# Five expert tiles planned from three batches' counts and run beside the last shared tiles, in a local-attention and mixture-of-experts kernel

## The chip, the cores and the metric

The kernel runs on one core of a Trainium2 chip. The metric is the device time of one execution in microseconds. The engines are PE (matmuls), DVE (VectorE), ACT (ScalarE), POOL (GpSimd) and SP (SyncE, which only issues DMAs here). Each has its own queue of instructions and goes through it in order; they wait for one another on semaphores that are written by hand.

## What is computed

Input x is 4 batches of 1024 tokens of 128 values, float32. The first half of the layer is pre-norm attention with 16 heads of 8 values, in which a token sees only itself and its two neighbours (around the end of the sequence). The second half normalizes again, sends each token through a shared feed-forward net (128 to 512 to 128, gelu) and through the best two of eight expert nets of the same shape, weighted by a softmax over the two logits, and adds all to x.

```
logits = xf @ router_w.T + router_b
sel_w, sel_idx = top_k(softmax(logits), 2);  sel_w = sel_w / sel_w.sum(-1)
shared_out = ffn(xf, shared_w1, shared_b1, shared_w2, shared_b2)
acc = sum over experts e of comb[:, e] * ffn(xf, w1[e], b1[e], w2[e], b2[e])
x = x + shared_out + acc
```

## The kernel before

**Attention**, batch by batch. `project` makes transposed x, q, k and v on PE; DVE multiplies q with the neighbouring k (`products`); PE sums by head (`score`); DVE and ACT make the softmax (`softmax_shift`, `exp_scores`, `softmax`, then the probabilities in two float32r parts, `probs_high` on ACT and `probs_low` on DVE). PE spreads them over the head's values (`spread_probs`), DVE multiplies v (`weigh`), PE applies Wo (`out_project`), DVE adds to x (`residual`). Then come the statistics (`stats2`), the inverse root (`scale2`, small dependent products on DVE), the normalized rows (`norm2_half`), their transposes (`transpose2` on PE, `transposed2` on ACT and DVE), the `router`, the choice of two experts (`choose`), and the place of each token in its expert's region (`rank` on PE, `place` on DVE). `place(c)` adds batch c's counts to `base`. The batches overlap: the order of the calls in each engine's program is written out by hand, and each engine waits in that order.

**Scatter.** POOL writes the 8192 chosen rows (each 128 values, a token number and an expert number, 520 bytes) to the DRAM tensor rows_by_expert, 16 indirect DMAs per batch (`scatter(c, ...)`, L508), after `rows_ready(c)`. Before it POOL made the low parts of the weights (L484) and the constants.

**Shared tiles.** 8 tiles of 512 tokens. For each, PE makes `shared_up` (12 matmuls), ACT the gelu into h_sb and h_hi, DVE h_lo (`shared_split`), PE `shared_down` (12 matmuls, L1319 to L1321), ACT adds the bias (`shared_out`), PE transposes back (`shared_back`, L1326), DVE adds to x (`shared_add`). Six of the eight tiles run ahead of the experts (`SH_BEFORE` is 6), two after them.

**Expert tiles.** 23 tiles of 512 rows. When all four batches are placed, DVE's `slot_tables` works out each tile's expert and first row, and `slot_biases` its biases. SP first stores a tile of padding behind each expert's last row and one more (`pad_rows`, nine stores, L411 and L413), then loads the weights of the first tiles, and waits for the pads and all four scatters before it loads any tile's rows (`load_rows`, L432). Tile i then goes through `slot_pe`, `slot_act`, `slot_dve` and `put_tile`: transposes of its rows (L1408), up (L1428 to L1430), gelu, split, down (L1441 to L1443), transposes back (L1414), four indirect DMAs on POOL that write the outputs by token (L591). `pipeline` runs it one tile ahead and two behind: step i transposes tile i+1, does up(i), the transposes back of tile i-2 and down(i-1).

**The end.** After the last two shared tiles ACT scales the first expert's output by gate1 (L822), DVE adds the second's by gate2 (L1195), POOL adds both, SP stores. The gates come from `gap`, the difference of the two best logits, by an exp on ACT (L804) and three operations on DVE (L1155 to L1157), ahead of the expert tiles. ACT needs its table changed for the exp and changed back for the gelu.

## Time and profile before

| | |
|---|---|
| median of 3 runs | 417.29 us (416.87 to 418.28) |
| the profiled execution, its own time | 417.02 us |
| its span, first to last instruction | 415.3 us |
| mean granted PE clock | 0.893 |
| busy, share of the span | PE 77%, DVE 65%, ACT 55%, POOL 54% |
| chain that ended last | PE 56%, DVE 18%, POOL 8%, issue 7%, DMA 4%, ACT 4% |

The span is what the profile shows; the time has another 1.7 us around it. Busy shares are means over stages with different limits: the attention to about 160, shared tiles to about 208, expert tiles from 213 to about 373, the last shared tiles and the sums after that. The granted clock is 1.00 at PE's full 2.4 GHz and 0.50 at 1.2 GHz.

### The profile page before, as it was taken

How to read it: one execution, taken by the hardware profiler on the slowest of the kernel's cores; microseconds unless marked ns; L12 is line 12 of the kernel's file. 1: busy time of each engine (PE TensorE's matmuls, PEld its weight loads, DVE VectorE, ACT ScalarE, POOL GpSimd, SP SyncE). 2: the span in 40 equal slices, each digit the busy share in tenths (PEclk: the TensorE clock that was granted, in tenths of full speed). 3: DMA queues.
4: the chain of work that ended last, by engine and by line, in shares of the span. 5: the costliest groups of instructions: out<-in, count | busy, mean ns of one | idle time of the engine just before them, and what ended most of it. 6: DMA issues, size and time to landing. Idle time of an engine off the chain costs nothing.

```text
span 415.3 us, 6084 instructions
## 1 busy us (share of the span) xinstructions
PE 319.7 (77%) x1528; PEld 245.1 (59%) x1528; DVE 270.6 (65%) x666; ACT 226.5 (55%) x421; POOL 223.2 (54%) x246
## 2 busy tenths in 40 slices
PE   2388989872488686999639999999999999768300
PEld 1233667631458484777438888888888888556200
DVE  2954678887558839879226676766667667426690
ACT  1175747331203502488347787877877878547640
POOL 2845234318777604778600166676676766765261
PEclk9998999995569869899668999999999999989855
DMA  6726392606141100139935787887878876200981
GB/s 173 216 51 192 99 316 55 228 0 254 53 184 47 51 2 19 54 91 173 250 84 161 232 259 230 244 246 225 259 222 238 253 242 209 80 0 2 308 248 51
DMA packets 50792, 65.35 MB, mean 157 GB/s; under 512 B 5692, under 2 KB 38975, under 8 KB 50768
## 3 DMA queue, kind: packets, MB, share of 16 engines
q1 hardware_dynamic: 44480, 54.14, 44.8%
q0 software_dynamic: 5568, 10.58, 9.1%
q10 hardware_dynamic: 720, 0.36, 0.5%
q8 instruction: 9, 0.15, 0.2%
q14 instruction: 15, 0.12, 0.1%
HBM read 43.71 MB, written 23.17 MB: 161 GB/s over the span
## 4 chain that ended last, share of the span: by engine, by line
PE 56%; DVE 18%; POOL 8%; issue 7%; DMA 4%; ACT 4%; DVEq 0%; POOLq 0%; SPq 0%; ACTq 0%
POOL rows_by_expert L508 8%; PE bank L1430 5%; PE bank L1429 5%; PE bank L1428 5%; PE bank L1443 5%; PE bank L1441 5%; PE bank L1442 5%; PE bank L1237 5%; PE bank L1257 4%; PE bank L1226 4%; DVE x_all L1195 3%; PE bank L1408 3%; PE bank L1414 3%; DMA x_all<-x 2%; DVE arena L879 2%
## 5 line engine op out<-in xcount | busy, mean ns | idle before, releaser
L591 POOL DMA_INDIRECT expert_outputs<-y_sb,y_row x92 | 93.8, 1019 | 68.9 <-ACT y_sb L775 45.4
L508 POOL DMA_INDIRECT rows_by_expert<-rows,pos x64 | 66.0, 1031 | 37.5 <-issue 19.1
L788 ACT ACTIVATE h_sb<-bank,b_tile 128x512 f32<-128x512 f32 x92 | 62.1, 703 | 32.3 <-PE bank L1443 31.1
L1179 DVE TENSOR_TENSOR h_lo<-h_sb,h_hi 128x512 fp32r<-128x512 f32 x92 | 63.3, 693 | 23.0 <-ACT h_hi L790 21.3
L1428 PE MATMUL bank<-work 128*128 128x512 f32 x92 | 38.7, 421 | 0.0
L1441 PE MATMUL bank<-h_hi,work 128*128 128x512 f32 x92 | 38.5, 418 | 0.0
L1430 PE MATMUL bank<-work 128*128 128x512 f32 x92 | 37.0, 402 | 0.0
L1429 PE MATMUL bank<-work 128*128 128x512 f32 x92 | 36.8, 400 | 0.0
L1443 PE MATMUL bank<-h_hi,work 128*128 128x512 f32 x92 | 36.7, 398 | 0.0
L1442 PE MATMUL bank<-h_lo,work 128*128 128x512 f32 x92 | 36.4, 396 | 0.0
L669 ACT ACTIVATE h_sb<-bank,sb_sb 128x512 f32<-128x512 f32 x32 | 21.9, 695 | 22.0 <-PE bank L1310 21.4
L790 ACT ACTIVATE h_hi<-bank,b_tile 128x512 fp32r<-128x512 f32 x46 | 31.9, 693 | 0.0
L1226 PE MATMUL bank<-arena,wcomb 128*128 128x512 f32 x48 | 27.2, 688 | 4.9 <-ACT arena L698 4.4
L1177 DVE CAST h_hi<-h_sb 128x512 fp32r<-128x512 f32 x46 | 19.7, 429 | 13.9 <-PE bank L1443 13.3
L1257 PE MATMUL bank<-attn_sb,arena 128*128 128x128 f32 x192 | 25.5, 295 | 3.7 <-DVE xt_lo L940 2.5
L1257 PEld LDWEIGHTS bank<-attn_sb,arena 128*128 128x128 f32 x192 | 24.8, 209 | 5.2 <-issue 3.2
L700 ACT ACTIVATE arena<-bank,bcomb 128x512 f32<-128x512 f32 x24 | 16.4, 686 | 19.5 <-PE bank L1226 19.5
L1170 DVE TENSOR_TENSOR work<-bank,work 128x512 fp32r<-128x512 f32 x23 | 15.9, 691 | 16.8 <-ACT work L770 16.8
L1237 PE MATMUL bank<-arena,score_mask 128*128 128x384 f32 x64 | 23.7, 523 | 2.0 <-DVE arena L879 2.0
L672 ACT ACTIVATE h_hi<-bank,sb_sb 128x512 fp32r<-128x512 f32 x28 | 19.5, 698 | 9.8 <-PE bank L1321 9.7
L890 DVE TENSOR_TENSOR arena<-bank,arena 128x384 f32<-128x384 f32 x32 | 16.6, 549 | 10.8 <-issue 7.5
L989 DVE TENSOR_TENSOR h_lo<-h_sb,h_hi 128x512 fp32r<-128x512 f32 x32 | 20.9, 687 | 2.5 <-ACT h_hi L672 2.4
(176 smaller groups left out, 727.2 us busy)
## 6 DMA issues: line engine op xcount, KB each, us to landing
work<-expert_weights SPq DMA_DIRECT2D x46, 512.0 KB, 4.5
expert_weights<-work SPq DMA_DIRECT2D x16, 512.0 KB, 3.2
xs<-rows_by_expert SPq DMA_DIRECT2D x23, 260.0 KB, 4.0
arena<-expert_outputs SPq DMA_DIRECT2D x6, 512.0 KB, 6.7
h_sb<-ew_t SPq DMA_DIRECT2D x10, 256.0 KB, 4.1
rows_by_expert<-pad_rows SPq DMA_DIRECT2D x9, 260.0 KB, 6.6
x_all<-x SPq DMA_DIRECT2D x4, 512.0 KB, 5.2
x_all<-bo POOLq DMA_DIRECT2D x4, 512.0 KB, 6.3
```

The source lines that it names most:

```text
L508: g.indirect_dma_start(xg[:, :], bass.IndirectOffsetOnAxis(ap=pos[:, c * TB + t:c * TB + t + 1], axis=0), rows[c % 2][:, t, :], None).then ...
L591: g.indirect_dma_start(yg[:, :], bass.IndirectOffsetOnAxis(ap=y_row[par][:, j:j + 1], axis=0), y_sb[par][:, j, :], None, bounds_check=last ...
L788: last = a.activation(h_sb[:, c, :], bank[c][:, :], ACT.Gelu_apprx_tanh, bias=bias)
L1179: v.tensor_tensor(h_lo[:, c, :], h_sb[:, c, :], h_hi[:, c, :].bitcast(fp32), ALU.subtract).then_inc(ph.h_lo, 1)
L1237: last = m.matmul(scores_at, score_mask[:, off:off + P], prod[:, :, grp * GT:(grp + 1) * GT], start=(grp == 0), stop=(grp == GROUPS - 1))
L1257: last = m.matmul(bank[5 + half][:, t * D:(t + 1) * D], weighted[half][:, n, t * P:(t + 1) * P], wo_sb, start=(n == 0), stop=(n == NEIGH - 1))
L1428: m.matmul(bank[c][:, :], w_hi, hi, start=True, stop=False)
L1429: m.matmul(bank[c][:, :], w_hi, lo, start=False, stop=False)
L1430: m.matmul(bank[c][:, :], w_lo, hi, start=False, stop=True).then_inc(ph.up, 1)
L1441: m.matmul(bank[DOWN][:, :], w_hi, h_hi[:, c, :], start=(c == 0), stop=False)
L1442: m.matmul(bank[DOWN][:, :], w_hi, h_lo[:, c, :], start=False, stop=False)
L1443: m.matmul(bank[DOWN][:, :], w_lo, h_hi[:, c, :], start=False, stop=(c == FC - 1))\
```

## The change

**Early tiles.** `EARLY` is 5. Once batch 2 is placed, `early_tables` (on DVE, behind `transposed2(3)`) counts each expert's full tiles in the first three batches (extra 0 instead of 511, so no partial tile) and takes the first five of them. `late_tables` works out the other 18 after `place(3)`, less the five. SP loads the first weights as soon as the early tables are there, then stores the pads, then waits only for the first three scatters; the fourth scatter, the pads and the late tables are waited for ahead of the rows of tile 5.

```diff
+EARLY = -(-(2 * (TOKENS - SEQ) - EXPERTS * (SLOT - 1)) // SLOT)
...
-            sp.wait_ge(pad_out, 16 * (EXPERTS + 1))
-            for c in range(BATCHES):
+            for c in range(BATCHES - 1):
                 sp.wait_ge(scattered[c], 16 * 2 * TB)
             load_rows(sp, 0, 0)
             load_rows(sp, 1, 1)
             load_rows(sp, 2, 0)
-            pipeline(sp, SLOT_TILES, 3, 0, load_tile, done=3)
+            for i in range(4):
+                if i == EARLY - 3:
+                    sp.wait_ge(tables, 2)
+                    sp.wait_ge(pad_out, 16 * (EXPERTS + 1))
+                    sp.wait_ge(scattered[BATCHES - 1], 16 * 2 * TB)
+                load_tile(sp, i, i % 2, i // 2)
+            steady(sp, 4, SLOT_TILES - 4, load_tile)
+            for i in range(SLOT_TILES - 3, SLOT_TILES):
+                load_tile(sp, i, i % 2, i // 2)
```
```diff
+            def early_tables():
+
+                tile_counts(0)
+                link(v.tensor_copy(ends[:, 0, 4:], n_int[:, :]))
+                running_sum()
+                link(v.tensor_scalar(used_ends[:, 1:], ends[:, 3, 4:], float(EARLY), None, ALU.min))
+                link(v.tensor_tensor(used[:, 0:EXPERTS], used_ends[:, 1:], used_ends[:, 0:EXPERTS], ALU.subtract))
+                link(v.tensor_tensor(used_step[:, :], used[:, 1:], used[:, 0:EXPERTS], ALU.subtract))
+                slot_tables(0, EARLY, used_ends[:, 1:], used[:, 0:EXPERTS], 0.0)
+
+            def late_tables():
+
+                tile_counts(SLOT - 1)
+                link(v.tensor_copy(n_tiles[:, :], n_int[:, :]))
+                link(v.tensor_tensor(ends[:, 0, 4:], n_tiles[:, :], used[:, 0:EXPERTS], ALU.subtract))
+                running_sum()
+                link(v.tensor_tensor(weight[:, :], ends[:, 0, 4:], used_step[:, :], ALU.subtract))
+                slot_tables(EARLY, SLOT_TILES - EARLY, ends[:, 3, 4:], weight[:, :], used[:, 0:1])
```

**Shared tiles 4 and 5 beside the first expert tiles.** The banks of the expert tiles are renumbered (up in 0, 1, 3, 4; rows transposed in 5; back in 6; down in 7).

```diff
-        TIN, DOWN, TOUT = 4, 5, 6
+        UP, TIN, TOUT, DOWN = (0, 1, 3, 4), 5, 6, 7
...
-            for i in range(2, SH_BEFORE):
-                if i + 1 < SH_BEFORE:
-                    shared_up(i + 1)
+            for i in range(2, SH_BEFORE - 1):
+                shared_up(i + 1)
                 shared_back(i - 1)
                 shared_down(i)
-            shared_back(SH_BEFORE - 1)
 
             def slot_pe(pe, i, par, half):
...
+            slot_pe(pe, -1, 1, -1)
+            shared_back(SH_BEFORE - 2)
+            shared_down(SH_BEFORE - 1)
+            slot_pe(pe, 0, 0, 0)
+            shared_back(SH_BEFORE - 1)
+            pipeline(pe, SLOT_TILES, 1, 2, slot_pe, done=2)
```
```diff
-            pipeline(dve, SLOT_TILES, 1, 2, slot_dve)
+            slot_dve(dve, -1, 1, -1)
+            shared_add(SH_BEFORE - 2)
+            shared_add(SH_BEFORE - 1)
+            pipeline(dve, SLOT_TILES, 1, 2, slot_dve, done=1)
```

ACT makes the first xs_hi between shared_gelu(5) and shared_out(5). The exp of the gap and the gates move behind the last shared tiles (with no change back to the gelu's table), and late_tables and the second half of the biases stand where slot_tables and slot_biases stood.

**Attention order, and POOL's.** On ACT, `transposed2(1)` moves behind `exp_scores(2)` and `probs_high(2)`. On PE, `score(3, ...)` moves ahead of `transpose2(1)`, and `rank(1)` behind `out_project(2, 1)`. POOL makes its constants before `scale1(0)`, and fills `pad_rows` before `scatter(2)` instead of before `scatter(3)`. DVE:

```diff
             products(3, 1)
+            softmax(2)
             scale2(1)
+            probs_low(2)
             norm2_half(1, 0)
             norm2_half(1, 1)
-            softmax(2)
+            weigh(2, 0, 1)
+            softmax_shift(3)
+            weigh(2, 2, 3)
             transposed2(1, 0)
             transposed2(1, 1)
-            probs_low(2)
-            weigh(2, 0, 1)
-            choose(1)
-            weigh(2, 2, 3)
-            place(1)
-            softmax_shift(3)
             weigh(2, 4, 5)
             softmax(3)
             weigh(2, 6, 7)
             residual(2, 0)
+            choose(1)
             probs_low(3)
             stats2(2, 0)
+            weigh(3, 0, 1)
             residual(2, 1)
-            weigh(3, 0, 1)
+            place(1)
             stats2(2, 1)
             weigh(3, 2, 3)
             scale2(2)
             norm2_half(2, 0)
             norm2_half(2, 1)
-            weigh(3, 4, 5, 6, 7)
+            weigh(3, 4, 5)
             shared_split(0, 0, 1)
+            weigh(3, 6, 7)
             transposed2(2, 0)
             transposed2(2, 1)
             residual(3, 0)
...
             transposed2(3, 0)
             transposed2(3, 1)
+            early_tables()
             shared_split(1, 0, 1)
```

DVE around the softmax of batch 2 and the norm of batch 1, before (rstd2 and mv2 belong to scale2 and norm2, soft and inv to the softmax, p_lo to probs_low, xt_lo to transposed2, L890 to weigh):

```order
L860 TENSOR_TENSOR soft<-bank2,top 128x384 [waits dve_step]
L879 TENSOR_TENSOR arena<-arena 128x3x512 [waits scores,halo_k]
L915 TENSOR_SCALAR neg_half<-mv2 128x8 [waits stat2]
L916 TENSOR_SCALAR rstd2<-mv2 128x8
...
L932 TENSOR_SCALAR rows1<-x_all,mv2,rstd2 128x128 [waits dve_step]
L932 TENSOR_SCALAR rows1<-x_all,mv2,rstd2 128x128 x7
L865 TENSOR_REDUCE inv<-soft 128x128 [waits exps]
L866 RECIPROCAL inv<-inv 128x128 [waits dve_step]
L867 TENSOR_TENSOR soft<-soft,inv 128x384 [waits dve_step]
L940 TENSOR_TENSOR xt_lo<-bank5,xt_hi 128x512 [waits xt_hi_done]
...
L873 TENSOR_TENSOR p_lo<-soft,p_hi 128x384 [waits probs_hi,probs]
L890 TENSOR_TENSOR arena<-bank3,arena 128x3x128 [waits y_ready,spread,halo_v]
```

The same place in the changed kernel (its line numbers are higher; L906 is weigh):

```order
L876 TENSOR_TENSOR soft<-bank2,top 128x384 [waits dve_step]
L895 TENSOR_TENSOR arena<-arena 128x3x512 [waits scores,halo_k]
L881 TENSOR_REDUCE inv<-soft 128x128 [waits exps]
L882 RECIPROCAL inv<-inv 128x128 [waits dve_step]
L883 TENSOR_TENSOR soft<-soft,inv 128x384 [waits dve_step]
L931 TENSOR_SCALAR neg_half<-mv2 128x8 [waits stat2]
L932 TENSOR_SCALAR rstd2<-mv2 128x8
...
L889 TENSOR_TENSOR p_lo<-soft,p_hi 128x384 [waits probs_hi,probs,dve_step]
L948 TENSOR_SCALAR rows1<-x_all,mv2,rstd2 128x128 x8
L906 TENSOR_TENSOR arena<-bank3,arena 128x3x128 [waits y_ready,spread,halo_v]
...
L875 TENSOR_REDUCE top<-bank2 128x128 [waits probs_lo,scores]
L876 TENSOR_TENSOR soft<-bank2,top 128x384 [waits dve_step]
```

The three softmax instructions now stand before scale2 and norm2 of batch 1, and softmax_shift(3) follows the first weigh of batch 2.

PE from the last matmul of shared tile 4's down, before:

```order
L1321 MATMUL bank6<-h_hi,sw 128x512
L1326 MATMUL bank6<-ident,yt0 128x128 [waits sh_yt]
...
L1319 MATMUL bank7<-h_hi,sw 128x512 [waits sh_h_lo,sh_y]
...
L1326 MATMUL bank7<-ident,yt1 128x128 [waits sh_yt]
...
L1408 MATMUL bank4<-ident,xs0 128x128 [waits ex_rows_in0]
...
L1408 MATMUL bank4<-ident,xs1 128x128 [waits ex_xs_lo,ex_rows_in1]
...
L1428 MATMUL bank0<-work 128x512 [waits ex_xs_lo,ex_w1_in0]
```

And in the changed kernel, where L1455 are the transposes of expert rows, L1376 shared_back, L1369 shared_down and L1478 the experts' up:

```order
L1371 MATMUL bank6<-h_hi,sw 128x512
L1455 MATMUL bank5<-ident,xs0 128x128 [waits ex_rows_in0]
...
L1376 MATMUL bank6<-ident,yt0 128x128 [waits sh_yt]
...
L1369 MATMUL bank7<-h_hi,sw 128x512 [waits sh_h_lo,sh_y]
...
L1455 MATMUL bank5<-ident,xs1 128x128 [waits ex_xs_lo,ex_rows_in1]
...
L1478 MATMUL bank0<-work 128x512 [waits sh_gelu,ex_xs_lo,ex_w1_in0]
...
L1376 MATMUL bank7<-ident,yt1 128x128 [waits sh_yt]
...
L1455 MATMUL bank5<-ident,xs0 128x128 [waits ex_xs_lo,ex_rows_in0]
...
L1478 MATMUL bank0<-work 128x512 [waits ex_gelu,ex_xs_lo,ex_w1_in1]
```

The transposes of tile 0, with their wait for its rows, now stand ahead of shared_back(4) and shared_down(5), and up(0) ahead of shared_back(5).

SP where the first rows are loaded, before:

```order
L410 TENSOR_LOAD pad_at [waits pad_ready,ends_known]
...
L411 DMA rows_by_expert<-pad_rows 128x4x130
L413 DMA rows_by_expert<-pad_rows 128x4x130
L421 TENSOR_LOAD slot_w [waits w_out3,w_out2,w_out4,w_out1,w_out5,w_out0,tables]
...
L423 DMA work<-expert_weights 128x1024
...
L431 TENSOR_LOAD slot_row [waits scattered2,scattered1,scattered3,scattered0,pad_out]
...
L432 DMA xs0<-rows_by_expert 128x4x130
L431 TENSOR_LOAD slot_row
```

And in the changed kernel:

```order
L419 TENSOR_LOAD slot_w [waits w_out3,w_out2,w_out4,w_out1,w_out5,w_out0,tables]
...
L421 DMA work<-expert_weights 128x1024
...
L447 TENSOR_LOAD pad_at [waits pad_ready,ends_known]
...
L448 DMA rows_by_expert<-pad_rows 128x4x130
L450 DMA rows_by_expert<-pad_rows 128x4x130
L429 TENSOR_LOAD slot_row [waits scattered2,scattered1,scattered0]
...
L430 DMA xs0<-rows_by_expert 128x4x130
L429 TENSOR_LOAD slot_row
```

The first weights stand ahead of the pads, and the loads of rows right behind them with neither pad_out nor scattered3 in their wait.

## Rows read from the trace of the kernel before

**Rows 1.** The profile page: its 40 slices, and its row of the expert split on DVE
```profile
PEclk9998999995569869899668999999999999989855
...
L1170 DVE TENSOR_TENSOR work<-bank,work 128x512 fp32r<-128x512 f32 x23 | 15.9, 691 | 16.8 <-ACT work L770 16.8
```

**Rows 2.** The chain that ended last, where the shared part ends (start, us, what)
```profile
205.00 4.33 DMA rows_by_expert<-rows,pos
210.13 2.87 DMA xs<-rows_by_expert
213.04 1.13 PE bank L1408 x4
```

**Rows 3.** Timeline of PE, 195 to 228 (start, us; idle before, releaser)
```profile
197.52 0.39 PE L1321 MATMUL bank<-h_hi,sw 128*128 128x512 f32 x1
200.67 1.12 PE L1326 MATMUL bank<-ident,yt 128*128 128x128 f32 x4 [2.77 <-ACT yt L680]
...
206.28 0.61 PE L1321 MATMUL bank<-h_hi,sw 128*128 128x512 f32 x1
...
221.46 0.48 PE L1428 MATMUL bank<-work 128*128 128x512 f32 x1
...
226.79 0.39 PE L1443 MATMUL bank<-h_hi,work 128*128 128x512 f32 x1
```

**Rows 4.** Timeline of POOL, where the scatter of batch 2 begins
```profile
160.72 0.99 POOL L508 DMA_INDIRECT rows_by_expert<-rows,pos  x1 [17.21 <-DVE pos L978]
```

**Rows 5.** Busy time: PE, PEld, DVE, ACT, POOL; PEclk; DMA share; GB/s
```profile
100.00:110.00 10.00, 5.50 (x25) 4.79 (x24) 4.17 (x8) 3.69 (x7) 7.76 (x8) 0.50 0.27 94
110.00:120.00 10.00, 5.66 (x29) 3.94 (x28) 7.28 (x23) 0.00 (x0) 8.16 (x9) 0.50 0.17 56
```

**Rows 6.** Timeline of POOL, 0 to 62
```profile
8.98 1.68 POOL L491 TENSOR_TENSOR rstd<-rstd,half_neg 128x8 f32<-128x8 f32 x1
...
17.92 0.14 POOL L541 MEMSET ends<- 128x48 f32 x1
```

**Rows 7.** Timeline of DVE, 0 to 36
```profile
12.38 4.64 DVE L851 TENSOR_SCALAR arena<-x_all,mv,rstd 128x128 f32<-128x128 f32 x8
```

**Rows 8.** Timeline of DVE in the attention, 84 to 165
```profile
92.31 1.27 DVE L921 TENSOR_TENSOR square<-rstd 128x8 f32<-128x8 f32 x1
...
97.67 0.17 DVE L921 TENSOR_TENSOR square<-rstd 128x8 f32<-128x8 f32 x1
...
118.48 2.99 DVE L974 TENSOR_TENSOR sel<-sel,slot_at 128x64 f32<-128x64 f32 x1
...
139.52 2.14 DVE L932 TENSOR_SCALAR rows<-x_all,mv,rstd 128x128 f32<-128x128 f32 x8
```

**Rows 9.** Timeline of PE in the attention, 84 to 165
```profile
146.55 5.46 PE L1257 MATMUL bank<-attn_sb,arena 128*128 128x128 f32 x24 [2.54 <-DVE xt_lo L940]
```

**Rows 10.** Timeline of DVE, 165 to 232: choose(3), expert_ends, first and last of slot_tables
```profile
171.40 0.23 DVE L949 TENSOR_TENSOR lg<-bank,rb_bc 128x64 f32<-128x64 f32 x1 [1.41 <-PE bank L1280]
...
177.39 0.17 DVE L1000 CAST pad_at<-base 128x8 int32<-128x8 f32 x1
...
183.08 0.15 DVE L1006 TENSOR_TENSOR n_tiles<-base,region_start 128x8 f32<-128x8 f32 x1
...
187.33 0.18 DVE L1025 TENSOR_SCALAR slot_w<-slot_expert 128x23 int32<-128x23 f32 x1
```

**Rows 11.** Timeline of SyncE's DMA issues, 84 to 232
```profile
183.74 9.72 SPq L411 DMA_DIRECT2D rows_by_expert<-pad_rows  x8
193.50 0.51 SPq L413 DMA_DIRECT2D rows_by_expert<-pad_rows  x1
```

**Rows 12.** DMA issues of 193 to 198 (engine, op, count, KB each, us to landing)
```profile
rows_by_expert<-pad_rows SPq DMA_DIRECT2D x2, 260.0 KB, 10.1
```

**Rows 13.** Timeline of ACT, 165 to 232
```profile
207.63 1.28 ACT L804 ACT_TABLE_LOAD   x1
```

**Rows 14.** Timeline of DVE, the last of the three gate operations
```profile
209.79 0.19 DVE L1157 TENSOR_TENSOR gate<-gate,gap 128x32 f32<-128x32 f32 x1
```

148 lines of the change are left out of this document (85 added, 63 removed).

## The prediction

> **What bounds the kernel now.** I read the page first, then the chain, then the timeline of each engine around the places the chain names. The page's granted clock has two low stretches, one in the attention (slices 10 to 12, and 15) and one ahead of the expert tiles (slices 20 and 21) [rows 1]. The chain shows why the second is there: it leaves the matmuls and runs through GpSimd's scatter. The last scattered rows land at 209.33, the first rows of an expert tile are loaded at 210.13 and land at 213.0, and only then does PE start [rows 2]. PE has run out of shared tiles by then. After the down matmuls of shared tile 4 (end 197.9) it waits 2.77 us for ACT, then runs shared tile 5's at half speed (0.61 to 0.63 us apiece where full speed gives 0.39), and the down matmuls of expert tile 0 end at 227.2 [rows 3]. So 197.9 to 227.2, 29.3 us, is the stretch to watch. From there the tiles follow each other at full clock up to slice 35 [rows 1], and the change leaves their work as it is. GpSimd is the reason for the late rows, and its own reason is the attention: scatter(2) started at 160.72 after 17.21 us of waiting for place(2) on DVE [rows 4]. DVE in turn was busy 4.17 and 7.28 of 10 us in 100:110 and 110:120, at a PE clock of 0.50 [rows 5]: there it is the order of the work, not its amount, that binds.
>
> **The change part by part.** I keep the times of before as the axis. S is by how much everything moves up to the end of shared_down(4).
>
> Start. GpSimd's constants occupied 10.66 (the end of scale1(0)) to 18.06, 7.4 us [rows 6]. Moved ahead of scale1(0) they begin at about 1.7, when GpSimd otherwise waits for x, and end at about 9.4 with the two new memsets; the two instructions of scale1(0) end by 11.5. norm1_first needs them at 12.38, when it begins anyway, so nothing is late. It took 4.64 us for eight instructions beside the constants [rows 7], where eight of the same shape take 2.14 in norm2 [rows 8]: at most 2.5 is gained. scale1(1)'s power, 1.68 us as scale1(0)'s [rows 6], now falls into it and may take that much back: at least 0.8. I take -1.5. The Trainium skill (SBUF — State Buffer, Who interferes with whom) says that GpSimd and such a VectorE operation shut each other out for a whole instruction; by it the gain would be 0.8, for the power would block all but the first of the eight.
>
> Attention. Before, DVE made scale2(1) and norm2(1) before softmax(2), and ACT made transposed2(1) before exp(2). scale2's first products took 1.27 us each beside GpSimd's weight splits [rows 8], against 0.17 when alone. Now softmax(2) goes first, the scores of batch 3 run on PE at about 90.5, where PE has nothing else to do, instead of behind rank(1), and choose(1) and place(1) sit behind most of batch 2. Walking DVE's and PE's new order with the durations of before: softmax(2) ends at 97, probs_low(2) 100.2, norm2(1) 102.3, router(1) 112.5, weigh(2,6..7) 121.5, choose(1) 126, place(1) 130.5, norm2(2) 137.5 (before 141.7 [rows 8]), out_project(3,0) starts at 141.5 (before 146.55 [rows 9]). That is -5. The walk also leaves out the 2.99 us that place(1)'s product took beside GpSimd [rows 8]. Bounds: -7.5 if the clock is full at out_project(3,0), which took 5.46 us at half [rows 9]; 0 if its waits fill the 8.6 idle microseconds of [rows 5] again. place(1) is 8 us later and scatter(1) with it, 131 to 151.5 for sixteen issues of 1.28 us; the 17.21 us that GpSimd waited [rows 4] covers that, so scatter(2) starts with place(2), at about 155. Without that cover, every microsecond would fall on scatter(2).
>
> New tables. early_tables is 19 small dependent instructions on DVE, after transposed2(3). The 17 of slot_tables took from 183.08 to 187.51, 4.4 us [rows 10]; I take 4.3. Behind it in DVE's queue wait split(1,0..1) and choose(3), and PE's rank(3) and shared_down(1) wait for choose(3). DVE had 1.41 us of waiting right before choose(3) [rows 10], which absorbs part: +2.9. late_tables and the two slot_biases come where DVE has slack between the splits of PE-bound shared tiles, as slot_tables did: 0; with no slack they would cost 1 us more than before.
> PE then stands idle some 3 us at rank(3), about as long as the 2.77 us after which it ran at half speed [rows 3]. Twelve down matmuls at half clock cost 2.3 us more; full clock 0. I take +1.2.
> S = -1.5 - 5 + 2.9 + 1.2 = -2.4.
>
> The expert tiles' start. On PE the order is now: transposes(0), back(4), down(5), transposes(1), up(0), back(5), transposes(2), up(1), down(0). The wait for ACT after down(4) stays, 2.8, with transposes(0) inside it; back(4) and down(5) at half clock 6.2 (200.67 to 206.89 [rows 3]); three groups of twelve full-speed matmuls, (227.18 - 221.46)/2 = 2.86 each [rows 3], 8.5; two groups of transposes 1.0; back(5) 0.5. After it DVE must make shared_add(5) and then xs_lo(1), for which transposes(2) wait, two instructions of 0.69 [rows 1] and a small one: 1.6. With 0.7 for rows that come late (next part) this is 21.3 instead of 29.3: -8.0. Behind the waiting transposes(0) stand all of these on PE, so what they wait is lost in full.
>
> When do rows(0) come? They need scatter(0) to scatter(2) alone, landed by about 180. But SyncE loads them after the nine pad stores. The ends were known at 177.56 [rows 10], while the pads began at 183.74 and took 10.3 us to issue [rows 11], having waited for the memsets of pad_rows; these now come before scatter(2). With choose(3) 3.6 earlier (-1.5 - 5 + 2.9) the pads issue from 174 to 184.3 and rows(0) at 184.6. The last two pads landed 10.1 us after their issue [rows 12], 19.9 after the first; the last one thus lands near 194, and rows(0) between 189 and 197. PE wants them at 195.5 and ACT's wait hides them to 197.6. Late by 0 to 3; I take 0.7.
> The expert outputs: put_tile(0) stands behind scatter(3) on GpSimd, which is through at about 198; tile 0's output comes after 218. Covered. Weights(0) and (1) are now loaded near 165, and the late rows are wanted only for tile 5, after scatter(3) has landed. The wider bank renumbering adds waits that end long before: 0.
>
> Tail. exp of the gap and the gates now follow the last shared tile. A table load is 1.28 us [rows 13] and the exp 0.2, then DVE's three gate operations, 0.8 with their gaps, the last being [rows 14]. ACT is done with shared_out(7) 1.5 us before DVE begins the sums, so of 2.4 us about 1.0 shows: +1.0 (0.7 to 1.5).
>
> Sum: -2.4 - 8.0 + 1.0 = -9.4. The profiled execution took 417.02 with a span of 415.3; 417.0 - 9.4 = **407.6**. The median before is 417.29, 0.3 above, within the spread of its runs, and I leave that out.
>
> **Rivals.**
> All the good ends (chance 0.17): start -2.5, attention -7.5, no half clock, no late rows. S = -7.1, stretch -8.7: 417.0 - 14.8 = 402.2. For it: the half clock of [rows 5] lies where PE waits, and the new order fills some of these waits. Against: it needs every one.
> The attention order gives nothing (0.15): its waits only change places, for one PE and one DVE serve both batches. S = +2.6, time 412.6.
> Rows late behind the pads, in part (0.07): rows(0) at 200 to 206. For it: the last two pads took 10.1 us to land though they were issued one right behind the other [rows 11, 12], so the transfers queue. Each microsecond beyond 197.6 costs one: 410 to 416.
> The same, slower than before (0.04): from the landing of rows(0) to the end of down(0) are 0.6 + 6.2 + 0.5 + 8.5 + 0.5 + 1.6 = 18 us, so the early tiles only pay while rows(0) land before 227.2 - 1.0 - 18 = 208.2. If pads, scatter(3) and row loads drag each other out until the 213.0 of before [rows 2], the time is 417.0 + 4.8 = 421.8, since shared tile 5 now stands behind them on PE where it used to fill the wait. Against it: the pads would have to take twice the 19.9 us.
> The Trainium skill (DMA: Bandwidth & Descriptors, Queues, rings and completion order) has it that each DMA engine takes a ring's descriptors in order; by it rows(0) can't overtake the last pad and land at 195 to 197, the late end of what I took from [rows 11, 12], and the time is 407 to 408.5.
> No change (0.02): gains and losses cancel between these.
> That the early tiles are not found can't be: 6144 rows of three batches in eight experts leave at least five full tiles of 512.
>
> **How the numbers follow.** The forecast (0.55) covers 404.5 to 411. Adding most of the first two rivals gives 402 to 413 for 8 in 10; the forecast's own range stands inside it, and late rows and no change are left out. About 0.3% is what a measurement can tell here. Faster 0.94 (0.55 + 0.17 + 0.15 + 0.07), same 0.02, slower 0.04.
>
> **What would show it.** Right: norm1_first's eight instructions in 2.2 to 4 us; norm2(2) ending 4 to 6 us earlier; scatter(2) starting at 152 to 156 with scatter(1) close before it; 3 us of PE idle at rank(3); the first transposes of expert rows at 194 to 199 with at most 2 us waited for DMA; down(0) ending at 215 to 219 instead of 227.2; the tile pace unchanged; a table load between shared_out(7) and the scaling. Wrong: out_project(3,0) no earlier than 145, PE waiting for xs after 200, or a slower tile pace because GpSimd, behind with scatter(3), holds y_sb.

## The result, and the profile after

| | before | changed |
|---|---|---|
| median | 417.78 us (4 runs) | 401.8 us (4 runs, 398.07 to 402.82) |
| ratio to before | | 0.9599, 95% interval 0.9527 to 0.967 |
| profiled execution | 417.02, span 415.3, clock 0.893 | 402.82, span 401.1, clock 0.913 |

The kernel is 4% faster. The forecast was 407.6 with a range of 402 to 413: right side, but the median lies 0.2 below the range. Profile against profile, 14.2 us were gained where 9.4 were forecast; by the medians it is 16.0. The ratios, here and below, leave out runs more than 1.5% above the fastest of the same kernel (two of c3's six and two of d4's six, and none elsewhere).

The slices of the page (as in [rows 1]; a slice is now 10.03 us):

```profile
PEclk9998999999579688989999999999999999889755
```

The low clock ahead of the expert tiles is gone (slices 20 and 21 of before). The one in the attention is shorter, and at the end of the expert tiles two slices now stand below 9 (35 and 36) where before had one. PE's timeline over the start of the expert tiles, to be held against [rows 3]:

```profile
192.76 0.39 PE L1371 MATMUL bank<-h_hi,sw 128*128 128x512 f32 x1
194.39 0.66 PE L1455 MATMUL bank<-ident,xs 128*128 128x128 f32 x4 [1.24 <-DMA xs<-rows_by_expert]
195.91 0.66 PE L1376 MATMUL bank<-ident,yt 128*128 128x128 f32 x4 [0.87 <-ACT yt L693]
...
198.95 0.39 PE L1371 MATMUL bank<-h_hi,sw 128*128 128x512 f32 x1
199.18 0.60 PE L1455 MATMUL bank<-ident,xs 128*128 128x128 f32 x4
...
202.39 0.60 PE L1376 MATMUL bank<-ident,yt 128*128 128x128 f32 x4
204.59 0.63 PE L1455 MATMUL bank<-ident,xs 128*128 128x128 f32 x4 [1.61 <-DVE work L1210]
...
210.32 0.40 PE L1495 MATMUL bank<-h_hi,work 128*128 128x512 f32 x1
```

The last down matmul of shared tile 4 ends at 193.15 (before 197.91), the last one of expert tile 0 at 210.72 (before 227.18). The stretch is 17.6 us for 29.3. PE's wait for ACT behind shared tile 4 still leads to back(4) 2.76 us after the down matmuls, but now the transposes of tile 0 stand in it. shared_down(5) behind it takes 0.39 or 0.40 us a matmul but for the first, not 0.61 to 0.63 as in the kernel before [rows 3].

The queues behind it: SyncE's issues, then DVE around choose(3) and POOL where the scatters start, to be held against [rows 11], [rows 10] and [rows 4]:

```profile
164.89 2.61 SPq L421 DMA_DIRECT2D work<-expert_weights  x3
172.40 9.82 SPq L448 DMA_DIRECT2D rows_by_expert<-pad_rows  x8
182.26 0.56 SPq L450 DMA_DIRECT2D rows_by_expert<-pad_rows  x1
183.93 13.50 SPq L430 DMA_DIRECT2D xs<-rows_by_expert  x3
```

```profile
159.88 0.16 DVE L1020 TENSOR_TENSOR n_tiles<-base,region_start 128x8 f32<-128x8 f32 x1
...
163.71 0.17 DVE L1047 TENSOR_SCALAR slot_w<-slot_expert 128x5 int32<-128x5 f32 x1
...
165.38 0.22 DVE L965 TENSOR_TENSOR lg<-bank,rb_bc 128x64 f32<-128x64 f32 x1
...
171.46 0.17 DVE L1016 CAST pad_at<-base 128x8 int32<-128x8 f32 x1
```

```profile
127.25 0.98 POOL L521 DMA_INDIRECT rows_by_expert<-rows,pos  x1 [7.30 <-DVE pos L994]
...
151.88 0.99 POOL L521 DMA_INDIRECT rows_by_expert<-rows,pos  x1 [3.24 <-DVE pos L994]
```

choose(3) starts at 165.38 (before 171.40), the pads at 172.40 (183.74), scatter(2) at 151.88 (160.72), with 3.24 us of waiting for place(2) where it was 17.21. The first rows are issued at 183.93, behind the pads; PE has them at 194.39.

With the two profiles the 14.2 us come apart like this (minus is a gain; places as in the prediction):

| stretch | forecast | measured | from |
|---|---|---|---|
| start, to the end of norm2(0) | -1.5 | -1.9 | 66.27 to 64.34 |
| attention, to the end of place(2) | -5 | -6.9 | 159.91 to 151.09, less the 1.9 |
| new tables, choose(2) to choose(3) | +2.9 | +2.9 | 17.56 to 20.41 long |
| choose(3) to the end of down(4) | +1.2 | +1.3 | 26.51 to 27.77 long |
| start of the expert tiles | -8.0 | -11.7 | 29.27 to 17.57 long |
| expert tiles, down(0) to the last | 0 | +1.2 | 144.80 to 146.03 long |
| the end, from the last down | +1.0 | +1.0 | 43.3 to 44.35 long |
| sum | -9.4 | -14.2 | |

The rounded terms add up to 14.1; the 14.2 is the difference of the two executions.

### The profile page after: what moved, and what is told of

Read it like the earlier page. It is cut to its first block, busy times and chain, and to the rows that moved or that the text cites. A ratio compares the mean times of both kernels' runs of the same rounds, so it can differ in the third digit from the quotient of the medians.

```text
span 401.1 us, 6116 instructions
## 1 busy us (share of the span) xinstructions
PE 318.2 (79%) x1528; PEld 245.3 (61%) x1528; DVE 264.9 (66%) x689; ACT 224.2 (56%) x419; POOL 224.2 (56%) x248
## 4 chain that ended last, share of the span: by engine, by line
PE 46%; DVE 10%; ACT 5%; issue 3%; DVEq 0%; POOLq 0%; ACTq 0%
PE bank L1480 5%; PE bank L1478 5%; PE bank L1479 5%; PE bank L1495 5%; PE bank L1494 5%; PE bank L1493 5%; DVE x_all L1244 4%; PE bank L1461 3%; PE bank L1455 2%; PE bank L1306 1%; ACT h_hi L685 1%; PE bank L1369 1%; PE bank L1370 1%; PE bank L1371 1%; ACT h_sb L682 1%
## 5 line engine op out<-in xcount | busy, mean ns | idle before, releaser
L521 POOL DMA_INDIRECT rows_by_expert<-rows,pos x64 | 66.9, 1045 | 29.3 <-issue 18.2
L1478 PE MATMUL bank<-work 128*128 128x512 f32 x92 | 38.5, 418 | 0.0
L682 ACT ACTIVATE h_sb<-bank,sb_sb 128x512 f32<-128x512 f32 x32 | 21.8, 694 | 24.2 <-PE bank L1359 21.4
L1306 PEld LDWEIGHTS bank<-attn_sb,arena 128*128 128x128 f32 x192 | 27.0, 224 | 3.7 <-DVE arena L906 3.3
L1306 PE MATMUL bank<-attn_sb,arena 128*128 128x128 f32 x192 | 27.5, 310 | 2.2 <-DVE xt_lo L956 1.4
L685 ACT ACTIVATE h_hi<-bank,sb_sb 128x512 fp32r<-128x512 f32 x28 | 19.4, 695 | 12.6 <-PE bank L1371 12.5
L906 DVE TENSOR_TENSOR arena<-bank,arena 128x384 f32<-128x384 f32 x32 | 16.5, 550 | 13.1 <-issue 8.3
L1286 PE MATMUL bank<-arena,score_mask 128*128 128x384 f32 x64 | 21.7, 488 | 2.0 <-DVE arena L895 2.0
```

Source lines behind the costliest of these rows:

```text
L521: g.indirect_dma_start(xg[:, :], bass.IndirectOffsetOnAxis(ap=pos[:, c * TB + t:c * TB + t + 1], axis=0), rows[c % 2][:, t, :], None).then ...
L1306: last = m.matmul(bank[5 + half][:, t * D:(t + 1) * D], weighted[half][:, n, t * P:(t + 1) * P], wo_sb, start=(n == 0), stop=(n == NEIGH - 1))
L1478: m.matmul(to, w_hi, hi, start=True, stop=False)
```

## The experiments

Each kernel was run 5 to 10 times beside runs of the kernel before on the same chip, and ratios are to those. Kernels with the same letter share them (a1 to a4, b1 to b4, c1 to c4, d1 to d4) and compare best with each other. The changed kernel itself was run once more as the base, a1.

> The changed kernel itself once more, unchanged, as the base of the comparisons with it. Its four runs so far gave 398.1 to 402.8 us at mean clocks of 0.930 to 0.911. Theory (the granted clock differs from run to run, not the order of the work): again a spread of some 4 us, and the runs with the higher mean clock are the shorter ones, about 2 us for each 0.01. Rival (something else varies, a DMA or a wait): the times do not go with the clock.

401.96 us, ratio 0.9649 (0.962 to 0.9679), with runs from 400.03 to 403.21. Six runs at clocks of 0.904 to 0.922 do not line up well: 400.03 has the highest clock (0.922), but 402.08 has 0.904 and 403.21 has 0.914. The shortest run does have the highest clock, but the order of the others does not follow the clock, so something else varies too.

**The start of the expert tiles.**

```diff
-            slot_pe(pe, -1, 1, -1)
             shared_back(SH_BEFORE - 2)
             shared_down(SH_BEFORE - 1)
+            slot_pe(pe, -1, 1, -1)
```


> PE makes shared_back(4) and shared_down(5) before the transposes of expert tile 0. PE's wait for ACT behind the down matmuls of shared tile 4 is then one piece of about 2.8 us again, with nothing in it. Theory (the two short waits kept PE's clock up): down(5) runs at half clock as before the change, 0.61 to 0.63 us apiece for 0.39, +2.4 us, and the split of the rows of tile 0 is covered by nothing, +2.0: 4.4 us over the changed kernel, near 406. Rival (the clock is high there whatever PE does): down(5) at full clock and only the +2.0, near 404. Second rival (the ACT wait covered all): no difference.

403.45 us, ratio 0.969 (0.9659 to 0.972), 1.5 us over a1 in the medians. PE:

```profile
188.65 0.39 PE L1371 MATMUL bank<-h_hi,sw 128*128 128x512 f32 x1
191.79 0.66 PE L1376 MATMUL bank<-ident,yt 128*128 128x128 f32 x4 [2.76 <-ACT yt L693]
...
193.07 0.63 PE L1369 MATMUL bank<-h_hi,sw 128*128 128x512 f32 x1
...
196.41 0.40 PE L1371 MATMUL bank<-h_hi,sw 128*128 128x512 f32 x1
196.65 0.60 PE L1455 MATMUL bank<-ident,xs 128*128 128x128 f32 x4
198.75 0.63 PE L1455 MATMUL bank<-ident,xs 128*128 128x128 f32 x4 [1.50 <-DVE work L1210]
```

Nothing stands in the wait, it is 2.76 us in one piece, and seven of the twelve matmuls of down(5) run at 0.63 us. The wait of 1.50 for xs_lo is the uncovered split. From the end of down(4) (189.04) to the end of down(0) (210.32) it is 21.3 us, in a1 192.24 to 209.80, 17.6: 3.7 more, where 4.4 was expected. Of the 3.7, 1.6 are the clock (back(4) and down(5) take 5.0 us for 3.4) and 2.1 the uncovered split. That this is also the 21.3 of the forecast is chance: the forecast had all of down(5) at half clock and no uncovered split. By the medians a2 is only 1.5 slower (1.7 by the ratios), which is nearer to the rival (full clock, near 404) than to the theory (near 406).

And an unbroken wait is not followed by the half clock every time. Here is PE in b3 (described below), which has no early tiles and the order of before at this place; L1327 is shared_back(4) and L1320 to L1322 are shared_down(5):

```profile
187.81 0.66 PE L1327 MATMUL bank<-ident,yt 128*128 128x128 f32 x4 [2.77 <-ACT yt L680]
188.22 0.47 PE L1320 MATMUL bank<-h_hi,sw 128*128 128x512 f32 x1
...
190.84 0.39 PE L1322 MATMUL bank<-h_hi,sw 128*128 128x512 f32 x1
```

The wait is 2.77 us in one piece and all of down(5) runs at full clock. It does so in b2 too, behind 2.76 us, and in b1 behind 2.87 us of waiting for rows(0). So of five unbroken waits of 2.76 to 2.87 us two were followed by the half clock (before, a2) and three were not (b1, b2, b3). Of the four waits with the transposes inside or ahead of them (the changed kernel, a1, c1, d4) none was. That the transposes kept the clock up is therefore not shown. That the level behind such a wait differs from execution to execution, as it does in the attention (below), is a rival that these runs leave standing. What the level costs is shown: back(4) and down(5) take 3.4 us at full clock, 5.0 in a2 and 6.2 before.

```diff
-            for c in range(BATCHES - 1):
+            for c in range(BATCHES):
                 sp.wait_ge(scattered[c], 16 * 2 * TB)
```


> SyncE waits for the fourth scatter too before it loads the first rows; tables, weights and the interleaving stay. Theory (the rows of three batches are what brings the gain): the last scatter is issued at 197.1 and lands some 4 us later, so rows(0) come at about 205 for 194.4, and PE, which has the transposes of tile 0 ahead of shared tile 5, stands still from 193 to 205: 10 us more, and 2 more where the clock falls; 411 to 414, of the 14.2 us gained about 11 gone. Rival (most of the gain is the attention's and the interleaving's): at most 5 us more, 407 or less.

409.02 us, ratio 0.9828 (0.9799 to 0.9856), 7.1 us over a1. Between both numbers: PE gets the rows at 201.24 after waiting 8.71 us, and only the transposes and the first three matmuls behind it run at half clock; down(4) to down(0) is 25.3 us. I had put the landing at 205 and twelve matmuls at half clock. So half of the whole gain (14.8 us in this group) hangs on taking the rows before the fourth scatter.

```diff
-            shared_back(SH_BEFORE - 2)
             shared_down(SH_BEFORE - 1)
+            shared_back(SH_BEFORE - 2)
             slot_pe(pe, 0, 0, 0)
```


> PE makes shared_down(5) before shared_back(4); it needs only h_lo(5), whose four parts are there at 192.5 to 196.0. Theory (the wait for ACT's yt is on the path): the 0.87 us wait goes, -0.9. Rival (the wait moves to the split or to the expert rows): 0.

398.31 us, ratio 0.9561 (0.9532 to 0.959), 3.65 us under a1, more than either theory. In the traces the stretch is 15.7 us for 17.6, so 1.8 are explained: in a1 the rows were there at once and the whole of the remaining wait for yt, 2.32 us, stood open. Another 1.2 comes at the end of the expert tiles, where one stretch at half clock is missing (the granted clock in 350:360 is 1.00 for 0.83); the edit does nothing there, and other kernels show either level at that place, so this part belongs to the execution. Profile against profile the gain is 2.7; the rest of the medians' 3.65 is within the spread of the runs. Why yt is late is ACT's queue, here in a1:

```profile
190.22 0.69 ACT L685 ACTIVATE h_hi<-bank,sb_sb 128x512 fp32r<-128x512 f32 x1 [1.05 <-PE bank L1371]
190.80 0.68 ACT L682 ACTIVATE h_sb<-bank,sb_sb 128x512 f32<-128x512 f32 x1
191.37 0.69 ACT L685 ACTIVATE h_hi<-bank,sb_sb 128x512 fp32r<-128x512 f32 x1
191.94 0.70 ACT L682 ACTIVATE h_sb<-bank,sb_sb 128x512 f32<-128x512 f32 x1
192.51 0.71 ACT L685 ACTIVATE h_hi<-bank,sb_sb 128x512 fp32r<-128x512 f32 x1
193.08 0.71 ACT L682 ACTIVATE h_sb<-bank,sb_sb 128x512 f32<-128x512 f32 x1
193.65 0.72 ACT L685 ACTIVATE h_hi<-bank,sb_sb 128x512 fp32r<-128x512 f32 x1
194.22 0.73 ACT L693 ACTIVATE yt<-bank,sb_sb 128x512 f32<-128x512 f32 x1
```

L682 and L685 are the gelu of shared tile 5, L693 is shared_out(4). The down matmuls of tile 4 ended at 192.24; their evacuation stands behind the gelu and starts at 194.22. Neither ACT nor PE is slow there; the order of ACT's queue makes the wait.

**Pads, and when the tables are made.** The nine pad stores (`PADS` for short) behind the first two loads of rows:

```diff
-            PADS
             for c in range(BATCHES - 1):
                 sp.wait_ge(scattered[c], 16 * 2 * TB)
             load_rows(sp, 0, 0)
             load_rows(sp, 1, 1)
+            PADS
             load_rows(sp, 2, 0)
```


> The changed kernel with SyncE's nine pad stores behind the loads of rows(0) and rows(1) and ahead of rows(2). Theory (the rows come late because the pads' transfers stand ahead of them): rows(0) land before 185 for 192 to 194, some 4 us after their issue for 10; PE's wait at the transposes of tile 0 goes, but its wait for ACT right behind takes all of it up: 0 to -1, 401 to 402. Rival (the pads now hold rows(2) or the late rows of tile 5): PE waits for DMA after 200, slower.

402.42 us, ratio 0.9628 (0.9605 to 0.965), the same as the changed kernel. The loads are issued at 175.02 and PE never waits for rows; it waits the 2.32 us for ACT instead. Its rows(0) landed 3.1 us after their issue, where in the changed kernel, with the pads ahead of them, it was 10.4. The time is as expected, and so rows that come late cost at most what ACT's wait does not cover.

```diff
-            early_tables()
+            link(v.tensor_copy(base_early[:, :], base[:, :]))
             shared_split(1, 0, 1)
...
             shared_split(1, 3)
+            early_tables()
             slot_biases(0, EARLY)
```
In it `tile_counts` of the early tables reads the copy, `base_early`.

> In the changed kernel a copy of the counts of three batches is taken where the early tables stood, and the 19 instructions of early_tables run after place(3), ahead of the first biases, where DVE has slack. Theory (the tables cost 2.9 us on DVE and the half clock after rank(3) 1.1): choose(3) about 4 earlier less the copy's 0.2, down(4) of the shared tiles ends near 188.5; but the pads and rows(0) behind them are only some 3.8 us earlier too, so PE waits little more than before the edit: 3.5 us less than the changed kernel, near 398.5. Rival (rows(0) do not come earlier, since scatter(2) or the weights hold them): PE waits for the rows instead and nothing is gained.

410.82 us, ratio 0.9829 (0.9785 to 0.9874): 9 us slower than a1 by the medians, 7.5 by the ratios. The theory missed that the weights wait for the tables too, and with them everything behind them in SyncE's program; the rival named the weights but expected no loss. SyncE in this kernel, and PE's transposes of expert rows:

```profile
174.76 2.62 SPq L422 DMA_DIRECT2D work<-expert_weights  x3
178.22 9.87 SPq L449 DMA_DIRECT2D rows_by_expert<-pad_rows  x8
188.13 1.95 SPq L451 DMA_DIRECT2D rows_by_expert<-pad_rows  x1
190.91 14.32 SPq L431 DMA_DIRECT2D xs<-rows_by_expert  x3
```

```profile
202.99 1.12 PE L1457 MATMUL bank<-ident,xs 128*128 128x128 f32 x4 [10.80 <-DMA xs<-rows_by_expert]
```

The weights go out at 174.76 for 163.95 in a1, the pads at 178.22, rows(0) at 190.91, and they are there 12 us after their issue. With the pads behind the rows:

> As b4_tables_later (which took 410.8, 9 us over the changed kernel), with the pads behind the first two loads of rows. Theory (there the pads, queued behind the later weights, held rows(0) until 203): rows(0) land near 183, PE's wait of 10.8 us goes, and the time is 398 to 402, about that of the changed kernel. Rival (DVE's later tables are the cost themselves, through the later splits of shared tiles 1 and 2): it stays above 405.

402.89 us (397.61 to 404.06), ratio 0.9621 (0.9564 to 0.9677). The 10.8 us wait is gone, so it was SyncE's order: rows(0) are issued at 179.90 for 190.91, and no transfer of the pads stands ahead of them. But down(4) ends at 193.78, no earlier than in the changed kernel: what rank(3) no longer waits for, PE waits for at h_lo (1.37 us at 177.15) and in lower clock (0.71 and 0.61 in 150:170). The 2.9 us of the tables on DVE were paid in another place, not saved.

**The attention and the constants, one part at a time.** b1 takes the changed kernel and puts the calls of DVE, PE and ACT back in the order of before; b2 is the kernel before with `scale1(0)` behind the constants; b3 adds the new order of calls to b2.

```diff
-            scale1(0)
             link(g.memset(score_mask[:, :], 1.0))
...
             g.memset(ends[:, :, :], 0.0).then_inc(const_ready, 1)
+            scale1(0)
```


> The changed kernel with the attention order of before on DVE, PE and ACT; GpSimd's earlier constants, the early tables and the interleaving stay. Theory (in the profiled executions the order gave 6.9 us up to place(2), and nothing later hides it): place(2) ends 7 us later, near 158, and the time is 7 us over the changed kernel, near 409. The forecast's own walk: 5 us, near 407. Rival (its waits only change places, or later waits for rows hide it): 0 to 2, near 402 to 404.

> The kernel before with one edit: GpSimd makes its constants before scale1(0). Theory (norm1_first is no longer held up, and GpSimd's power does not hold it up in turn): its eight instructions take 2.1 us for 4.6, and 1.9 us are carried through to the end. Rival one (the power shuts DVE out in turn): 0.8. Rival two (a later wait of PE or DVE takes it up): 0.

> The kernel before with the constants first and the new attention order on DVE, PE and ACT, and no early tiles. Theory (the parts add up): place(2) ends 8.8 us earlier, near 151, the scatters with it, and the time is 8.8 less than before, near 408; the early tiles and the interleaving would then be worth the other 6. Rival (the two parts of the change need each other: the attention's gain only shows when the rows are taken early, for GpSimd's scatters set the end): at most 4 less than before.

| | median | ratio (95%) |
|---|---|---|
| b1, old attention order | 407.38 | 0.9752 (0.9716 to 0.9788) |
| b2, constants first | 414.66 | 0.9924 (0.9896 to 0.9952) |
| b3, constants and new order | 407.28 | 0.976 (0.9723 to 0.9796) |

The constants alone give 3.2 us (2.0 to 4.3), more than any of the three expectations; b2's norm1_first is one row:

```profile
12.83 2.14 DVE L851 TENSOR_SCALAR arena<-x_all,mv,rstd 128x128 f32<-128x128 f32 x8
```

The eight operations take 2.14 us for 4.64 [rows 7], and GpSimd's power runs beside them without holding them up. b2's profile carries 2.4 us to the end, and norm2(0) ends at 63.68 for 66.27. In the changed kernel norm1_first takes 2.14 us too (12.92 to 15.06), and it starts 0.54 later than before (12.38), as the loads of x came later; that makes the 1.9 of the table above. It starts as late in b2 (12.83), which is 0.7 ahead at norm2(0) all the same; where that comes from was not looked into.

b1 came out near the forecast's own walk (407) rather than near the 409 of the profiles, b3 near the 408 of its theory. The new order on top of the constants gives 6.8 (0.9924 to 0.976), and the early tiles, with all that goes with them, on top of that 4.6 (0.976 to a1's 0.9649). In the other order of building up, the early tiles give 7.2 (b2 to b1) and the attention 4.3 (b1 to a1). Each such difference is uncertain by some 2 us (a1 was measured in another group), so the parts may well add up, with the attention at 4 to 7 and the early tiles at 4.5 to 7.

**The clock in the attention.** out_project(3,0) showed two lengths in executions that are alike up to it, here in a1 and in b3:

```profile
136.69 5.46 PE L1306 MATMUL bank<-attn_sb,arena 128*128 128x128 f32 x24 [1.35 <-DVE xt_lo L956]
```

```profile
136.60 2.92 PE L1258 MATMUL bank<-attn_sb,arena 128*128 128x128 f32 x24 [1.36 <-DVE xt_lo L940]
```

a2, whose program is a1's up to shared tile 4, has 2.92 as well. Of the 13 profiles with nothing added to PE's waits, 8 have 5.46, 3 have 2.92, and 2 have 4.54 and 4.57. What is behind it moves with it: in b3 choose(2) starts at 141.24, in a1 at 144.09. This may be most of the spread between runs of one kernel, which is 3 to 5 us, but only one execution of each kernel was profiled. The Trainium skill (TensorE: Matmul & The Clock Gate, Part 1: The HAM clock gate) says of the slow matmuls at the start of a kernel that their number varies from run to run. Here the 5.46 and the 2.92 show the like in the middle of one.

c3 puts twelve matmuls without a use in the wait ahead of it (two places of the edit are shown):

```diff
+            def fill(to, n):
+                for _ in range(n):
+                    m.matmul(to[:, :], sw[:, 0, 0:P], xt_hi[:, 0:SLOT], start=True, stop=True)
...
+            pe.wait_ge(routed, 2)
+            fill(bank[SH_OUT], 12)
             transpose2(2, 0, 1)
```


> The changed kernel with one addition: twelve matmuls of 128x512 whose result nothing reads, in PE's wait of 3.1 us for the rows of norm2(2), into a bank that is free. They do no work. Theory (the clock falls in that wait, and out_project(3,0) right behind it takes 5.46 us at half clock in most runs and 2.92 at full clock in some): it takes 2.92 in every run, the spread of the runs shrinks, and the median is 2 to 2.9 us under the changed kernel, near 399.5. Rival (the runs differ in something else, or the DVE behind it binds): out_project(3,0) shorter, but the median within 0.5 of the changed kernel.

397.84 us, ratio 0.9521 (0.9502 to 0.9539). That is 4.6 us under c1, which ran beside it and takes the time of the changed kernel. PE in c3, where L1381 are the added matmuls:

```profile
128.59 2.96 PE L1381 MATMUL bank<-xt_hi,sw 128*128 128x512 f32 x12
131.82 0.66 PE L1316 MATMUL bank<-ident,rows 128*128 128x128 f32 x4 [0.28 <-DVE rows L948]
...
136.60 2.92 PE L1306 MATMUL bank<-attn_sb,arena 128*128 128x128 f32 x24 [2.20 <-DVE xt_lo L956]
```

The clock is 1.00 from 120 to 150. The gain is more than the 2 to 2.9 expected. Profile against profile it is 4.8: down(4) ends 3.6 us earlier (189.43 for 193.01), of which out_project(3,0) gives 2.5, and the expert tiles take 1.3 less (144.81 for 146.09), because one stretch at half clock is missing at their end, where nothing was added. And the spread did not shrink: four runs took 397.6 to 397.9 (clock 0.93) and two 406.3 (0.905). What happened in the two was not profiled and stays open. In d1 and d3 below out_project(3,0) took 4.54 with the same matmuls ahead of it. It took 2.92 in three of five profiles with them and in three of 13 without, so they may make the full clock likelier, and not sure.

c4 has such matmuls in seven waits; of the further places the two of the end are, in `slot_pe`:

```diff
+                if isinstance(i, int) and i in (tiles - 1, tiles):
+                    pe.wait_ge(ph.xs_lo, tiles)
+                    fill(bank[TIN], 12 if last_up else 9)
```

> The changed kernel with such matmuls in seven of PE's waits: 22 before transpose2(1), 8 before router(1), 12 before transpose2(2), 12 before transpose2(3), 13 before rank(3), and 12 and 9 in the two waits for ACT at the end of the expert tiles. Theory (each stretch at half clock behind a wait costs what its matmuls take longer): -2.9 at out_project(3,0), -1.1 behind rank(3), -1.0 behind transpose2(3), -1.3 at the end of the expert tiles, -1 to -2 in 100 to 117: 6 to 8 us, near 395. Rival (at the end and in 100 to 117 DVE and ACT bind, and matmuls added ahead of late inputs make PE late): less than 3.5 us.

398.45 us, ratio 0.9544 (0.951 to 0.9577), clock 0.95: 4.0 us under c1 by the medians, 3.5 by the ratios, so nearer to the rival than to the theory's 6 to 8. With the matmuls in 93 to 107 choose(1) comes 3.5 us earlier than in a1, but norm2(2) does not end earlier (133.33 for 132.88), so PE's matmuls did not bind there. At the end of the expert tiles both low stretches are gone. The 3.3 us that down(4) is earlier (188.91) go to waiting for rows(0), 3.42 us at 192.33, and to a half clock behind it.

**A version that beats both.**

```diff
-            for i in range(SH_BEFORE, SH_TILES):
-                shared_out(i)
-
+            shared_out(SH_BEFORE)
             act.wait_ge(gap_ready, BATCHES)
             a.activation(gap[:, :], gap[:, :], ACT.Exp).then_inc(gap_exp, 1)
+            shared_out(SH_BEFORE + 1)
```
DVE's three gate operations move in the same way, to between shared_add(6) and shared_add(7). Together with the edits of a4 and c1 this is c2. d1 adds matmuls as in c3, d3 is d1 without c1's edit, and d2 is d1 with

```diff
                                     ALU.subtract).then_inc(ph.xs_lo, 1)
+                    if isinstance(i, int) and i == 0:
+                        shared_add(SH_BEFORE - 1)
...
-            shared_add(SH_BEFORE - 1)
```

> The changed kernel with three edits: shared_down(5) ahead of shared_back(4) on PE (about -2.7 alone), the pads behind the first two loads of rows, and the exp of the gap and the gates between the last two shared tiles (ACT's shared_out(6) and (7), DVE's shared_add(6) and (7)), where ACT and DVE wait 3.5 us for PE. Theory: the gates no longer stand between shared_add(7) and the sums, -1.0; sum -3.7 to -4.5 from the changed kernel, near 397.5. Rival (the table load comes ahead of shared_out(7) and makes it late): only the -2.7 to -3.5.

> The three edits together (shared_down(5) first, pads behind the first two loads of rows, gates between the last shared tiles) and idle matmuls, whose result nothing reads, in five waits of PE: before transpose2(2), transpose2(3), rank(3) and in the two waits for ACT at the end of the expert tiles; none before transpose2(1) and router(1). Theory: the parts add up, -3.7 for the three edits, -2.9 for out_project(3,0), -1.1 behind rank(3), -1.3 at the end of the tiles: 9 us under the changed kernel, near 393. Rival (rows(0), which waited on the scatter of batch 2, come late for the earlier PE): PE waits at the transposes of tile 0, near 396.

> As d1_matmuls_and_three_edits, but with the pads ahead of the loads of rows, as in the changed kernel. Theory (the transfers of the pads stand ahead of rows(0) in the same queue): rows(0) land near 192, PE is there at 188 to 189 and waits 3 us or more, and may run at half clock behind it: 3 to 5 us over d1. Rival (the queue does not hold them; rows(0) wait for the scatter of batch 2 in both): the same as d1.

> As d1_matmuls_and_three_edits, and DVE makes y_rows and xs_lo(1) ahead of shared_add(5). Theory (PE's 1.61 us wait before the transposes of tile 2 is DVE's queue order: xs_lo(1) stands behind shared_add(5), which waits for shared_back(5)): the wait goes, -1.0 to -1.6 from d1. Rival (ACT's xs_hi(1) or its gelu of tile 0 is late instead): PE waits in up(1) or down(0) as long, and the time is that of d1.

| | median | ratio (95%) |
|---|---|---|
| c2, three edits | 398.31 | 0.9532 (0.9508 to 0.9556) |
| d1, and matmuls in five waits | 394.34 | 0.9479 (0.9441 to 0.9516) |
| d3, as d1, pads first | 394.16 | 0.9469 (0.9433 to 0.9504) |
| d2, as d1, xs_lo(1) before shared_add(5) | 392.58 | 0.9442 (0.9405 to 0.9479) |

c2: from the last down matmul of the experts to the end it is 43.3 us again (353.26 to 396.6), for 44.35 in the changed kernel, so the 1.0 of the gates is back. c2 and a4 differ by 1.2 us in the ratios, within their intervals. d1 is at 394.3 where 393 was expected. d3 equals d1: the pads cost nothing even for a PE that ends down(4) 1.9 us earlier than in a1 (at 3.3 us earlier, in c4, it did wait). The rival's time is right and its reason is not: rows(0) landed 3.0 us after their issue at 173.77 in d1, and 7.6 us after their issue at 182.79 in d3. The pads do hold them, but at 190.4 they came just as PE ended down(4) (190.37). In other executions with the pads ahead it was up to 12.1 us (b1). d2: the order of DVE's queue was the last wait of this stretch; 1.8 us by the medians, 1.5 by the ratios. PE runs from the transposes of tile 0 to the end of down(0) almost without one, 9.81 of 10 us busy:

```profile
180.00:190.00 10.00, 9.91 (x48) 7.69 (x46) 8.66 (x13) 8.91 (x16) 8.09 (x7) 1.00 1.20 183
190.00:200.00 10.00, 9.81 (x51) 7.88 (x50) 6.71 (x14) 7.76 (x13) 2.13 (x3) 1.00 0.57 144
200.00:210.00 10.00, 10.00 (x51) 8.26 (x50) 7.77 (x16) 7.25 (x13) 0.00 (x0) 1.00 0.85 270
```

Its stretch from down(4) (188.42) to down(0) (202.24) is 13.8 us. At 392.58 it is 2.3% under the changed kernel's 401.96 by time and 2.1% by the ratios.

## Why the prediction was off, point by point

**The start of the expert tiles is the step that failed** (-8.0 forecast, -11.7 measured). The prediction says: "back(4) and down(5) at half clock 6.2". They took 3.4 (195.91 to 199.34), since the clock did not fall: 2.8 us of the 3.7. Another 0.7 are rows(0), which PE had at 194.39, within ACT's wait, and 0.2 the rest. I took the clock of [rows 3] as certain. No bound had the other level either: the rival of all good ends puts the stretch at -8.7, still with the 6.2 in it. With the full clock there the sum would have been 404.8. Why the clock held stays open. The transposes of tile 0 inside the wait may be the reason, but it also held behind unbroken waits of 2.76 to 2.87 us in b1, b2 and b3, and fell in a2. In the kernel before the level at this place cost nothing, since PE then waited for rows anyway: b2 and b3 have the full clock and a stretch of 29.7 and 29.4 us, before has the half clock and 29.3. Once the rows come early it counts in full. The groups of matmuls, the wait of 1.6 for xs_lo(1) and the 2.8 for ACT came out as worked out.

**Attention** (-5, measured -6.9 in the profile, 4.3 to 6.8 in b1 and b3). The mechanism held, the walk along the queues was too late: router(1) at 112.5 where it came at 107.1 (109.0 on the axis of before), choose(1) at 126 for 120.7, norm2(2) ending at 137.5 for 135.6. The half clock at out_project(3,0) was kept, as forecast. That it differs between executions, by 2.5 us, I had only as a bound.

**Start** (-1.5, measured -1.9 here and -3.2 in b2). The price of the power, which I put against the gain, was nothing: eight instructions in 2.14 us beside a power that took 1.71 on GpSimd at the same time. The rule of the Trainium skill that I weighed there (SBUF — State Buffer, Who interferes with whom) would have left 0.8; this case's rows don't bear it out for this pair of operations.

**New tables** (+2.9) and the half clock behind rank(3) (+1.2) were right to 0.1. PE waited 3.31 us and then ran eight of the twelve down matmuls at 0.57 to 0.63. The 1.2 was the middle between all twelve at half clock and none, so its agreement is in part luck. b4 and d4 show that the cost can't be moved away simply.

**Pads and rows.** The pads were issued 172.40 to 182.8 (forecast 174 to 184.3), rows(0) at 183.93 and there 10.4 us later. By the Trainium skill (DMA: Bandwidth & Descriptors, Queues, rings and completion order) each DMA engine takes the descriptors of a ring in order, so that rows(0) land behind the last pad. The traces agree: with the pads ahead rows(0) landed 7.6 (d3) to 12.1 us (b1) after their issue, with the pads behind 3.1 (c1) and 3.0 (d1). They do not tell the order in the ring from the pads merely keeping the same DMA engines busy. That the late rows would cost 0.7 was wrong; ACT's wait covered it.

**The expert tiles** were said to be unchanged. They lost 1.2 us: behind the waits of 2.86 and 2.39 us for yt at their end PE ran at half clock twice (clock 0.83 in 340:360), where before had it once. The same waits stand in both kernels, and the kernels above show either level behind them, so this too belongs to the execution.

**Tail** (+1.0) was right, and c2 takes it back.

**The range** had 402 as its low end, from the 402.2 of all good ends together. The start (-1.9, bound -2.5) and the attention (-6.9, bound -7.5) stayed within their bounds; only the stretch (-11.7, bound -8.7) passed its own, by the clock. That the median fell just outside and not just inside is also chance: the four runs go from 398.07 to 402.82, and the profiled one, which the table adds up to, is inside.

## What to carry to other kernels

When a wait on PE is to be broken by other work, price what follows at both clock levels, and carry both into the range. Here the level behind a wait of 2.8 us decided 2.8 us of a stretch of 17.6, as much as the wait itself, and one trace of the kernel before did not tell which it would be. When an engine waits for another, look first at what stands ahead of the late instruction in that engine's own queue: yt behind gelu(5), xs_lo(1) behind shared_add(5) and the gates behind shared_add(7) were all order, and changing the order around them gave some 4.5 us (1.8, 1.8 and 1.0) without a faster instruction. A step that moves a table also moves everything that SyncE issues behind it (b4).

## What the runs showed of the hardware

- One wait of PE can be followed by either clock level. Behind 2.76 to 2.87 us in one piece PE ran at half clock in two profiles (before, a2) and at full clock in three (b1, b2, b3). Behind the 2.86 us at the end of the expert tiles both levels are seen too. The clock held behind 1.24 and 0.87 us with transposes between (the changed kernel) and behind 2.32 us that followed transposes (a1, c1, d4). It was at half behind 3.42 us (c4) and 8.71 us (a3).
- One group of 24 matmuls took 2.92 or 5.46 us in executions of the same program up to it (a2, a1), and what stood behind it started later by about as much (2.85 us at choose(2), b3 and a1).
- Matmuls whose result nobody reads, put in PE's waits, raised the mean clock from 0.913 (c1) to 0.934 (c3) and 0.95 (c4), and the medians are 4.6 and 4.0 us lower. Not all of that is theirs (1.3 us of c3's came where nothing was added), and two of c3's six runs took 406.3.
- GpSimd's power beside VectorE's tensor_scalar cost VectorE nothing (0.27 us an instruction either way).
- A load of 260 KB issued by SyncE behind nine stores of 260 KB landed 7.6 to 12.1 us after its issue (d3, b1), and 3.0 to 3.1 us when it was issued ahead of them (d1, c1).
